# Storing the projected sums of a gated stage in three transfers in three successive strips, instead of in one

## Chip, core and metric

The kernel runs on one core of one Trainium2 chip. The core has TensorE (PE; its weight loads are shown as PEld), VectorE (DVE), ScalarE (ACT), GpSimd (POOL) and SyncE (SP), which computes nothing here and issues the DMA transfers. The metric is device time in microseconds (us) of one execution.

## What is computed

Four layers, each of the form x = x + f(groupnorm(x)), on x of shape (4, 48, 256, 256): an attention over channels, two layers of recurrent sweeps, and a gated feed-forward layer with a filter on 8 by 8 patches. The change touches the last layer alone, which the reference computes as

```python
h = jnp.einsum('bchw,oc->bohw', x, w_in)
h = jax.lax.conv_general_dilated(h, w_dw, window_strides=(1, 1), padding='SAME', feature_group_count=2 * HID, ...)
x1, x2 = jnp.split(h, 2, axis=1)
h = jax.nn.gelu(x1, approximate=False) * x2
y = jnp.einsum('bchw,oc->bohw', h, w_out)
...
f = jnp.fft.rfft2(yp.astype(jnp.float32)) * fft_w
```

The gated stage of the kernel (`gated_phase`, tiles with the prefix `gf_`) makes y, the projected sums, and stores it to a DRAM tensor `mixed`. The stage behind it (`filter_phase`, prefix `fi_`) reads `mixed` and does the filter.

## The kernel before

The gated stage walks over 4 batches of 32 strips of 8 image rows, 128 strips in all (numbered 0 to 127 here; a batch border lies between strips 31 and 32, 63 and 64, 95 and 96).

For a strip, ACT normalises rows, POOL makes sums of rows (line 944), ACT rounds them to a high part (`full_high`, line 914), and POOL subtracts to get the low part (`full_low`, line 950). Each part is then copied on the chip by three transfers that SP issues (lines 847 to 849), into the upper partitions of `full_high` or `full_low` and into `left`. There are two buffers (slots) of each, so the copies of a strip are made while the PE is at the strip before.

The PE then does 120 matmuls on the strip (line 1480): in each run of five, the first two read the high part, the third the low part, the last two `left`. It waits for the high copies before the first of them and for the low copies before the third. A strip has two halves of three tiles, 20 matmuls to a tile. The DVE takes each tile out of PSUM (lines 1542 to 1550), ACT does the gelu, the DVE multiplies (lines 1563 and 1564). Behind the first half of a strip the PE projects the strip before it (lines 1463 and 1464, 32 matmuls), and the DVE copies these sums to `stage` (line 1522, `move`, semaphore `moved`). The last strip of a batch has no strip behind it in the batch, so its own projection and its copies follow it at once.

`stage` holds four strips (`QS = 4`) in each of two buffers, which a store of 128 x 96 x 32 floats takes to `mixed`. There are 8 stores to a batch (`QB`), 32 in all. Before the DVE writes a buffer again it waits until the store that reads it has landed.

SP works through one list in order, and waits where the list says so (`hold`). For strip u of a batch it waits for the high part and issues its three copies, then the same for the low part. Behind each even strip it also waits until ACT has normalised the rows, and issues the load of new rows (`gf_raw`, line 820). In the kernel before, the stores are part of that list at these places:

```python
if hb >= 4 and hb % 2 == 0:
    store(b, hb // 2 - 2)
```

so that stores 0 to 5 of a batch stand behind the copies of strips 8, 12, 16, 20, 24 and 28 and ahead of the load there, and

```python
store(b, QB - 2)
store(b, QB - 1)
```

stand behind strip 31, ahead of the first copies of the next batch. Store 7 waits for the DVE's copies of strip 31. The list is a loop over three batches and one copy of the body for the last.

Of the kernel before, what the change touches and what calls it, by code (L numbers as in the profile page):

```python
# [24 lines left out]
B, C, H, W = 4, 48, 256, 256  # L25
# [738 lines left out]
NSTRIP = H // STRIP  # L764
# [3 lines left out]
LEAD = 2  # L768


class RowStream:
# [62 lines left out]
        if after_batch:  # L834
            after_batch(B - 1)

    def sync_batch(self, sp, b, before_load, between, last):

        n = self.rows * PITCH - 1
        for u in range(NSTRIP):  # L840

            for q, made, done in (("high", self.rounded, self.next_high), ("low", self.rest, self.next_low)):
                self.ph.hold(sp, made, AHEAD + NSTRIP * b + u + 1)
                full = self.full[q][u % self.slots][:, :, :].rearrange("p r j -> p (r j)").bitcast(F32)
                left = self.left[u % self.slots][:, :, :].rearrange("p r j -> p (r j)").bitcast(F32)
                at = 0 if q == "high" else LEFT
                sp.dma_start(full[C2:128, 0:n], full[0:128 - C2, 1:n + 1]).then_inc(done[u % self.slots], 16)
                sp.dma_start(left[at + C - (128 - C2):at + LEFT, 1:n + 1], full[C:C2, 0:n]).then_inc(done[u % self.slots], 16)
                sp.dma_start(left[at:at + C - (128 - C2), 0:n], full[128 - C2:C, 1:n + 1]).then_inc(done[u % self.slots], 16)

            if u % 2 == 0:
                before_load(b, u // 2)
                if u // 2 + LEAD < NB:
                    self.load(sp, b, u // 2 + LEAD)
                elif not last:
                    self.load(sp, b + 1, u // 2 + LEAD - NB)
            elif between:
                between(b, u // 2)

    def wait_normed(self, sp, b, hb):  # L860
        self.ph.hold(sp, self.normed, NB * b + hb + 1)
# [531 lines left out]
def gated_phase(nc, p, src, scale, shift, mixed):  # L1393
# [6 lines left out]
    with Phase(nc, "gf") as ph:  # L1400
# [5 lines left out]
        rs = RowStream(nc, ph, src, scale, shift, 2 * len(TILES))  # L1406
# [11 lines left out]
        stage = [ph.sb(f"stage{k}", [128, NC, G * QS]) for k in range(2)]  # L1418
        taken, gelued, gated, mid = ph.sem("taken"), ph.sem("gelued"), ph.sem("gated"), ph.sem("mid")
        projected, moved = ph.sem("projected"), ph.sem("moved")  # L1420
        w_in, zeroed = ph.sem("w_in"), ph.sem("zeroed")
        stored = [ph.sem(f"stored{k}") for k in range(2)]
# [4 lines left out]
        @block.sync  # L1427
        def _(sp):
            sp.dma_start(w_out[:, :, :], p["w_out"]).then_inc(w_in, 16)
            def store(b, q):  # L1430
                ph.hold(sp, moved, 2 + 2 * NSTRIP * b + 2 * QS * (q + 1))
                sp.dma_start(mixed[:, :, bass.ds(QB * b + q, 1), :].rearrange("p m q n -> p m (q n)"),
                             stage[q % 2][:, :, :]).then_inc(stored[q % 2], 16)

            def before_load(b, hb):
                rs.wait_normed(sp, b, hb)
                if hb >= 4 and hb % 2 == 0:
                    store(b, hb // 2 - 2)

            def last_stores(b):  # L1440
                store(b, QB - 2)
                store(b, QB - 1)

            rs.sync(sp, before_load, last_stores)
            for k in range(2):
                sp.wait_ge(stored[k], 16 + 16 * QB * B // 2)

        @block.gpsimd
        def _(pool):
# [62 lines left out]
        @block.vector  # L1512
        def _(dve):
            def move(b, s):

                q, sq = s // QS, s % QS
                if sq == 0:
                    dve.wait_ge(stored[q % 2], 16 * (QB // 2 * b + q // 2 + 1))
                out = stage[q % 2][:, :, :].rearrange("p m (g s) -> p g m s", s=QS)
                for j in range(2):  # L1520
                    dve.wait_ge(projected, 4 + 2 * NSTRIP * b + 2 * s + j + 1)
                    nc.vector.tensor_copy(out[:, 4 * j:4 * j + 4, :, sq],
                                          px_sum[j][:, 0:4 * NC].rearrange("p (g m) -> p g m", g=4)).then_inc(moved, 1)

            for k in range(2):
                nc.vector.memset(hid_c[k][0:64, :, :], 0.0).then_inc(zeroed, 1)
            dve.sem_inc(taken, 3)
            dve.sem_inc(gated, 4)
            dve.sem_inc(projected, 4)
            dve.sem_inc(moved, 2)  # L1530
            for k in range(2):
                dve.sem_inc(stored[k], 16)
            with dve.Fori(0, B) as b:
                for h in range(NH):
                    k, u, j = h % 2, h // 2, h % 2
                    for n, tile in enumerate(TILES):
                        out = {0: x_a[k], 1: x_b, 2: x_c[k]}[tile]
                        v = 3 * NH * b + 3 * h + n
                        m = [four[tile][t // 2][:, (t % 2) * HN:(t % 2 + 1) * HN] for t in range(4)]
                        rs.wait_conved(dve, b, 3 * h + n)  # L1540
                        dve.wait_ge(taken, 3 + v)
                        nc.vector.tensor_copy(second[:, :], m[2]).then_inc(mid, 1)
                        dve.wait_ge(mid, 2 * v + 1)
                        nc.vector.tensor_tensor(both[:, 0, :], m[1], second[:, :], ALU.add)
                        nc.vector.tensor_tensor(both[:, 1, :], m[1], second[:, :], ALU.subtract).then_inc(mid, 1)
                        dve.wait_ge(mid, 2 * v + 2)

                        dve.wait_ge(gated, 2 + NH * b + h + (2 if tile == 1 else 1))
                        nc.vector.tensor_tensor(out[:, 0, :], both[:, 0, :], m[0], ALU.add)
                        nc.vector.tensor_tensor(out[:, 1, :], both[:, 1, :], m[3], ALU.subtract).then_inc(taken, 1)  # L1550
                    dve.wait_ge(projected, 2 * NSTRIP * b + 2 * u + 2)

                    def hid(t, lo, hp):
                        w = t[u % 2][lo:128, :, :].rearrange("p g (w h x) -> p (g w) h x", w=2, h=2)[:, :, hp]
                        return w.rearrange("p a (i j) -> p i a j", j=HALF)[:, 2 * j:2 * j + 2]

                    def px(t, lo, hp):
                        return t[lo:128, hp, :].rearrange("p (i a j) -> p i a j", i=2, j=HALF)

                    dve.wait_ge(gelued, 2 * NH * b + 2 * h + 2)  # L1560
                    dve.wait_ge(taken, 3 + 3 * NH * b + 3 * h + 3)
                    for hp in range(2):
                        nc.vector.tensor_tensor(hid(hid_c, 64, hp), px(gelu_c[k], 64, hp), px(x_c[k], 64, hp), ALU.mult)
                        last = nc.vector.tensor_tensor(hid(hid_a, 0, hp), px(x_a[k], 0, hp), px(x_b, 0, hp), ALU.mult)  # L1564
                    last.then_inc(gated, 1)
                    if j == 0 and u:
                        move(b, u - 1)
                move(b, NSTRIP - 1)


QS = 4
QB = NSTRIP // QS

# [4 lines left out]
def filter_phase(nc, p, mixed, patches, out):  # L1580
# [6 lines left out]
    with Phase(nc, "fi") as ph:  # L1587
# [94 lines left out]
        def _(dve):  # L1682
# [6 lines left out]
            def add(i, k):  # L1689
# [3 lines left out]
                for n in range(QN):  # L1693
                    po, half = n // 2, n % 2
                    dve.wait_ge(filtered, 2 * QN + QN * c + n + 1)
                    for bb in range(2):
                        b = 2 * half + bb
                        r = res[k][:, po, :].rearrange("p (g b q s) -> p b q g s", g=W // 32, b=B, q=QB)[:, b]
                        z = sums[n][:, bb * 256:bb * 256 + 256].rearrange("p (q g s) -> p q g s", q=QB, g=W // 32)
# [158 lines left out]
```

## Time and profile before

| | us |
|---|---|
| median of 3 runs | 11473.8 (11467.65 to 11477.14) |
| span of the profiled execution | 11476.0 |
| the gated stage in it, from the first to the last of its strips' matmuls | 8497.4 to 11025.4 |

The profiled execution was taken on the same core and has no other time than its span, which is 2.2 us above the median. Times in the rows below are counted from the start of that span. "Granted clock" (PEclk) is the share of the full TensorE clock that the chip granted; 1.00 is 2.4 GHz and 0.50 is 1.2 GHz. PE times overlap, since matmuls are pipelined: what counts is from the start of one to the start of the next.

### The profile page before, as it was taken

Reading aid. Unit: us, or ns where it says so; the run is one execution under the profiler, and the core shown is the slowest. Engines: PE = TensorE matmul, PEld = TensorE weight load, DVE = VectorE, ACT = ScalarE, POOL = GpSimd, SP = SyncE. Lnnn points to the kernel's source line nnn. Section 1 sums busy time; section 2 is a strip of 40 time slices with the busy share of each in tenths; the row PEclk is TensorE's granted clock in tenths of the full one; section 3 lists DMA queues with packets and bytes.
Section 4 is the critical chain, followed back from the end, with each engine's and each line's share of the span. In section 5 each row is a group of like instructions: output and inputs, shape, how many; then the busy total and the mean of one; then the engine's idle time right before and its main releaser. Section 6 shows DMA issues by size and latency. Waiting matters only on the chain. (4 is left out here: it accounts for less than half of the span.)

```text
span 11476.0 us, 229342 instructions
## 1 busy us (share of the span) xinstructions
PE 10327.3 (90%) x76604; PEld 9507.3 (83%) x76604; DVE 7582.3 (66%) x19436; ACT 3280.8 (29%) x3654; POOL 5475.9 (48%) x5025
## 2 busy tenths in 40 slices
PE   0899998788889998999899998999959899998989
PEld 0899998555579998998799998988859899898964
DVE  6444544222268886878778877866668788787854
ACT  0222222322222451024321550056533233222310
POOL 0777774333345554555455554554434454444410
PEclk9999999999999999999999999987779999999999
DMA  8888885999966467779765568789957777776779
GB/s 180 165 160 157 156 154 106 195 198 194 194 155 175 132 175 165 175 164 215 171 165 154 156 165 174 177 183 220 211 114 127 116 123 118 123 124 114 126 216 362
DMA packets 1563267, 1910.07 MB, mean 166 GB/s; under 512 B 843434, under 2 KB 1434128, under 8 KB 1471888
## 3 DMA queue, kind: packets, MB, share of 16 engines
q1 hardware_dynamic: 1562512, 1900.86, 76.5%
q8 instruction: 370, 6.06, 0.2%
q14 instruction: 385, 3.15, 0.1%
HBM read 781.57 MB, written 578.81 MB: 119 GB/s over the span
## 5 line engine op out<-in xcount | busy, mean ns | idle before, releaser
L745 POOL TENSOR_TENSOR rl_wide<-rl_wide,rl_state 96x512 f32<-96x512 f32 x510 | 818.9, 1606 | 770.5 <-ACT rl_state L659 770.5
L277 PE MATMUL du_sum<-du_high,sw_down_high 96*96 96x256 f32 x6132 | 1080.3, 285 | 60.5 <-DVE du_high L339 33.0
L277 PE MATMUL du_sum<-du_low,sw_down_high 96*96 96x256 f32 x6132 | 1114.9, 290 | 0.1
L277 PE MATMUL du_sum<-du_high,sw_down_low 96*96 96x256 f32 x6132 | 1072.3, 283 | 0.0
L1480 PE MATMUL gf_four<-gf_full_high,l_w_hid_full_high 128*128 128x256 f32 x3072 | 894.9, 291 | 114.7 <-DMA gf_left<-gf_full_high 114.7
L1480 PE MATMUL gf_four<-gf_full_low,l_w_hid_full_high 128*128 128x256 f32 x3072 | 883.7, 288 | 79.8 <-DMA gf_left<-gf_full_low 79.7
L944 POOL TENSOR_TENSOR gf_sums<-gf_block 96x520 f32<-96x520 f32 x512 | 602.7, 1207 | 687.3 <-DVE gf_hid_a L1564 680.9
L950 POOL TENSOR_TENSOR gf_full_low<-gf_sums,gf_full_high 96x2080 fp32r<-96x2080 f32 x128 | 595.3, 4651 | 635.7 <-DVE gf_hid_a L1564 630.7
L277 PEld LDWEIGHTS du_sum<-du_high,sw_down_high 96*96 96x96 f32 x6132 | 825.4, 163 | 68.8 <-DVE du_high L339 34.8
L1480 PE MATMUL gf_four<-gf_full_high,l_w_hid_full_low 128*128 128x256 f32 x3072 | 882.3, 287 | 0.0
L1480 PE MATMUL gf_four<-gf_left,l_w_hid_left_twice 128*128 128x256 f32 x3072 | 880.9, 287 | 0.0
L350 POOL TENSOR_TENSOR du_low<-du_lines,du_high 96x128 fp32r<-96x128 f32 (+1 forms) x1024 | 617.0, 603 | 552.6 <-DVE du_lines L340 552.6
L1480 PE MATMUL gf_four<-gf_left,l_w_hid_left_low 128*128 128x256 f32 x3072 | 879.0, 286 | 0.0
L350 POOL TENSOR_TENSOR rl_low<-rl_lines,rl_high 96x128 fp32r<-96x128 f32 (+1 forms) x1024 | 616.5, 602 | 548.8 <-DVE rl_lines L340 548.8
L350 POOL TENSOR_TENSOR du_low<-du_state,du_high 96x128 fp32r<-96x128 f32 x1020 | 614.9, 603 | 518.7 <-DVE du_state L340 518.7
L652 ACT COPY rl_sum<-rl_lines 96x512 f32<-96x512 f32 x510 | 303.0, 594 | 1853.0 <-PE rl_sum L286 1852.6
L277 PEld LDWEIGHTS du_sum<-du_high,sw_down_low 96*96 96x96 f32 x6132 | 827.0, 163 | 0.0
L277 PEld LDWEIGHTS du_sum<-du_low,sw_down_high 96*96 96x96 f32 x6132 | 791.5, 163 | 36.4 <-issue 0.5
L950 POOL TENSOR_TENSOR qk_full_low<-qk_sums,qk_full_high 96x2080 fp32r<-96x2080 f32 x128 | 595.4, 4652 | 394.5 <-ACT qk_full_high L914 394.5
L453 ACT COPY du_wide<-du_state 96x512 f32<-96x512 f32 x510 | 622.7, 1221 | 509.7 <-DVE du_state L340 509.7
L950 POOL TENSOR_TENSOR va_full_low<-va_block,va_full_high 96x1300 fp32r<-96x1300 f32 x128 | 381.0, 2999 | 766.1 <-ACT va_full_high L914 766.1
L1383 DVE TENSOR_TENSOR va_raw<-va_sum,va_raw 96x512 f32<-96x512 f32 x256 | 175.8, 687 | 819.7 <-PE va_sum L1357 819.7
(219 smaller groups left out, 29994.6 us busy)
## 6 DMA issues: line engine op xcount, KB each, us to landing
du_wide<-x SPq DMA_DIRECT2D x32, 3072.0 KB, 17.0
up<-du_wide SPq DMA_DIRECT2D x32, 3072.0 KB, 20.9
rl_wide<-up SPq DMA_DIRECT2D x128, 768.0 KB, 15.9
rl_wide<-x SPq DMA_DIRECT2D x128, 768.0 KB, 16.6
x<-rl_wide SPq DMA_DIRECT2D x128, 768.0 KB, 13.5
down<-du_lines SPq DMA_DIRECT2D x28, 3072.0 KB, 23.8
du_lines<-down SPq DMA_DIRECT2D x28, 3072.0 KB, 16.4
right<-rl_lines SPq DMA_DIRECT2D x28, 3072.0 KB, 23.4
```

The lines of the kernel that those rows point to most:

```text
L277: mm = self.nc.tensor.matmul(self.half_line(r, c), w[0:kk, k, :], x[0:kk, (r - 1) % RING, 2 * c:2 * c + 2, k:k + PAIRS], start=(n == 0 and ...
L350: self.nc.gpsimd.tensor_tensor(self.low_of(r, 2 * c, nb), state[:, 0:nb], self.high_of(r, 2 * c, nb), ALU.subtract)\
L453: nc.scalar.copy(result(k, r), by_sub_block(state[:, (TURN + r) % DEPTH])).then_inc(placed, 1)
L652: nc.scalar.copy(ch.line(t), lines[n % 2][:, at].rearrange("p b n -> p (b n)")).then_inc(ch.filled, 1)
L745: nc.gpsimd.tensor_tensor(at, at, by_sub_block(row), ALU.add).then_inc(placed, 1)
L944: last = g.tensor_tensor(self.sums4[:, 4 * t:4 * t + 4, :], d[x], d[y], op)
L950: g.tensor_tensor(self.full["low"][u % self.slots][0:C2, :, :], rows, self.full["high"][u % self.slots][0:C2, :, :], ALU.subtract).then_in ...
L1383: nc.vector.tensor_tensor(v, sums[g % 4][0:C2, :].rearrange("p (i k j) -> p i k j", i=4, j=HALF), v, ALU.add).then_inc(added, 1)
L1480: mm = nc.tensor.matmul(four[tile][t // 2][:, (t % 2) * HN:(t % 2 + 1) * HN], w[0:k, t, 128 * tile:128 * tile + 128], px[0:k, 4 * t + 2 * ...
```

## The change

Each store is made in three parts of 32 of the 96 columns (`PART`). Store n of the whole stage (0 to 31) is issued in parts behind the strips 4n + 6, 4n + 7 and 4n + 8 of the whole stage, and behind the load, where that strip has one. For stores 6 and 7 of a batch that reaches into the next batch: the parts of store 6 stand behind strips 30, 31 and (next batch) 0, those of store 7 behind strips 2, 3 and 4 of the next batch. The semaphore counts go up threefold. SP's list is now written out for all four batches.

```diff
+    def sync_strips(self, sp, before_load, after_strip):
...
+        for hb in range(LEAD):
+            self.load(sp, 0, hb)
+        for b in range(B):
+            self.sync_batch(sp, b, before_load, None, b == B - 1, after_strip)
...
             elif between:
                 between(b, u // 2)
+            if after_strip:
+                after_strip(NSTRIP * b + u)
...
-            def store(b, q):
-                ph.hold(sp, moved, 2 + 2 * NSTRIP * b + 2 * QS * (q + 1))
-                sp.dma_start(mixed[:, :, bass.ds(QB * b + q, 1), :].rearrange("p m q n -> p m (q n)"),
-                             stage[q % 2][:, :, :]).then_inc(stored[q % 2], 16)
-
-            def before_load(b, hb):
-                rs.wait_normed(sp, b, hb)
-                if hb >= 4 and hb % 2 == 0:
-                    store(b, hb // 2 - 2)
-
-            def last_stores(b):
-                store(b, QB - 2)
-                store(b, QB - 1)
-
-            rs.sync(sp, before_load, last_stores)
+            def store(n, part):
+
+                ph.hold(sp, moved, 2 + 2 * QS * (n + 1))
+                m = slice(part * PART, part * PART + PART)
+                sp.dma_start(mixed[:, m, n, :], stage[n % 2][:, m, :]).then_inc(stored[n % 2], 16)
+
+            def store_after(strip):
+
+                n, part = (strip - STORE_FROM) // QS, (strip - STORE_FROM) % QS
+                if n >= 0 and part < PARTS:
+                    store(n, part)
+
+            rs.sync_strips(sp, lambda b, hb: rs.wait_normed(sp, b, hb), store_after)
+            for strip in range(NSTRIP * B, NSTRIP * B + STORE_FROM + QS):
+                if (strip - STORE_FROM) // QS < QB * B:
+                    store_after(strip)
...
-                    dve.wait_ge(stored[q % 2], 16 * (QB // 2 * b + q // 2 + 1))
+                    dve.wait_ge(stored[q % 2], 16 * PARTS * (QB // 2 * b + q // 2 + 1))
...
+PARTS = 3
+PART = 2 * C // PARTS
+STORE_FROM = 6
```

Two places in SP's list, which is what the change moves. The first is inside a batch. Before, behind the low copies of strip 8 (the rows of L847 to L849 are the copies of a strip, high and then low, `ISA` is a wait):

```order
L847 DMA gf_full_low<-gf_full_low 32x2079
L848 DMA gf_left<-gf_full_low 48x2079
L849 DMA gf_left<-gf_full_low 16x2079
L74 ISA x2
L1432 ISA
L1432 DMA mixed<-gf_stage 12288x1x32
L820 ISA
L820 DMA gf_raw<-x 96x32x64
L74 ISA
L847 DMA gf_full_high<-gf_full_high 32x2079
```

Now, from the load behind strip 6, through the first part of store 0 and the copies of strip 7, to its second part:

```order
L820 DMA gf_raw<-x 96x32x64
L1445 DMA mixed<-gf_stage 128x32x32
L856 DMA gf_full_high<-gf_full_high 32x2079
L857 DMA gf_left<-gf_full_high 48x2079
L858 DMA gf_left<-gf_full_high 16x2079
L856 DMA gf_full_low<-gf_full_low 32x2079
L857 DMA gf_left<-gf_full_low 48x2079
L858 DMA gf_left<-gf_full_low 16x2079
L1445 DMA mixed<-gf_stage 128x32x32
```

One transfer of 12288 rows of 32 floats ahead of the load has become three of 4096 such rows, each with the copies of a strip between it and the next, and the load goes first. The second place is the batch border. Before, from the low copies of strip 31 to the high copies of the next batch's first strip:

```order
L849 DMA gf_left<-gf_full_low 16x2079
L74 ISA
L1432 ISA
L1432 DMA mixed<-gf_stage 12288x1x32
L74 ISA
L1432 ISA
L1432 DMA mixed<-gf_stage 12288x1x32
L829 REGISTER_ALU
L829 COMPARE_AND_BRANCH
L847 DMA gf_full_high<-gf_full_high 32x2079
```

Now, from the second part of store 6 behind strip 31, over the border, to the third part behind strip 32 and the high copies of strip 33:

```order
L1445 DMA mixed<-gf_stage 128x32x32
L856 DMA gf_full_high<-gf_full_high 32x2079
L857 DMA gf_left<-gf_full_high 48x2079
L858 DMA gf_left<-gf_full_high 16x2079
L856 DMA gf_full_low<-gf_full_low 32x2079
L857 DMA gf_left<-gf_full_low 48x2079
L858 DMA gf_left<-gf_full_low 16x2079
L820 DMA gf_raw<-x 96x32x64
L1445 DMA mixed<-gf_stage 128x32x32
L856 DMA gf_full_high<-gf_full_high 32x2079
```

Between the copies of strip 31 and those of strip 32 stood both last stores, the second with its wait for the DVE; now one part of store 6 stands there, and store 7 comes two strips later. The other engines' instructions are the same and in the same order.

## Rows read from the trace of the kernel before

**Rows 1.** The page's first line.

```profile
span 11476.0 us, 229342 instructions
```

**Rows 2.** Waits from 8480 to 11040: engine, line, releaser; total us, times, longest.

```profile
PE gf_four L1480 <- DMA gf_left<-gf_full_high: 114.7, 15, 44.7
...
PE gf_four L1480 <- DMA gf_left<-gf_full_low: 79.7, 28, 4.6
```

**Rows 3.** Busy time by stretch (start:end, length, engines, PEclk, DMA share, GB/s).

```profile
8518.80:8645.10 126.30, 126.30 (x1067) 126.30 (x1066) 114.26 (x283) 39.16 (x48) 67.68 (x37) 1.00 0.66 114
8645.10:9090.30 445.20, 424.27 (x3498) 422.42 (x3497) 373.97 (x920) 134.49 (x163) 215.33 (x115) 0.98 0.77 126
9286.10:9728.70 442.60, 422.87 (x3498) 421.02 (x3497) 374.01 (x920) 134.52 (x163) 215.43 (x115) 0.98 0.77 127
9924.60:10373.30 448.70, 428.19 (x3498) 426.14 (x3497) 373.95 (x920) 134.50 (x163) 215.24 (x115) 0.97 0.76 125
10569.00:11007.50 438.50, 424.24 (x3499) 422.99 (x3499) 373.67 (x921) 129.13 (x156) 210.69 (x111) 0.98 0.75 125
```

**Rows 4.** Timeline of SP around store 5 of batch 0: start, length, issue.

```profile
9025.68 0.99 SPq L1432 DMA_DIRECT2D mixed<-gf_stage  x1
9026.87 11.42 SPq L820 DMA_DIRECT2D gf_raw<-x  x1
9038.50 2.65 SPq L847 DMA_DIRECT2D gf_full_high<-gf_full_high  x1
...
9045.36 0.59 SPq L849 DMA_DIRECT2D gf_left<-gf_full_low  x1
```

**Rows 5.** DMA issues from 9041 to 9046: last low copy of strip 29, us to landing.

```profile
gf_left<-gf_full_low SPq DMA_DIRECT2D x1, 129.9 KB, 7.7
```

**Rows 6.** Timeline of the PE in strip 29: the first matmul of the low part.

```profile
9053.07 0.58 PE L1480 MATMUL gf_four<-gf_full_low,l_w_hid_full_high 128*128 128x256 f32 x1 [2.30 <-DMA gf_left<-gf_full_low]
```

**Rows 7.** Last low copy of strip 31: SP's issue, and (DMA, 9076 to 9083) its landing.

```profile
9082.59 0.60 SPq L849 DMA_DIRECT2D gf_left<-gf_full_low  x1
...
gf_left<-gf_full_low SPq DMA_DIRECT2D x1, 129.9 KB, 5.8
```

**Rows 8.** Timeline of the PE: first matmul of strip 31.

```profile
9090.33 0.28 PE L1480 MATMUL gf_four<-gf_full_high,l_w_hid_full_high 128*128 128x256 f32 x1
```

**Rows 9.** Stretch in which a store has the DMA engines to itself (last: GB/s).

```profile
9122.00:9131.00 9.00, 0.00 (x0) 0.00 (x0) 0.00 (x0) 0.00 (x0) 0.00 (x0) 0.50 0.92 147
```

**Rows 10.** Waits of SP's queue from 8480 to 11040.

```profile
SPq L75 <- DVE gf_stage L1522: 140.3, 4, 35.5
```

**Rows 11.** Timeline of the PE at the border of batches 0 and 1.

```profile
9118.42 0.39 PE L1464 MATMUL gf_px_sum<-gf_w_out,gf_hid_c 128*128 128x96 f32 x2
9137.84 0.58 PE L1480 MATMUL gf_four<-gf_full_high,l_w_hid_full_high 128*128 128x256 f32 x1 [19.04 <-DMA gf_left<-gf_full_high]
```

**Rows 12.** Timeline of the DVE at that border.

```profile
9118.84 0.80 DVE L1522 COPY gf_stage<-gf_px_sum 128x384 f32<-128x384 f32 x1 [1.58 <-PE gf_px_sum L1464]
9147.09 0.42 DVE L1542 COPY gf_second<-gf_four 128x256 f32<-128x256 f32 x1 [27.45 <-PE gf_four L1480]
```

**Rows 13.** Timeline of SP at that border.

```profile
9119.90 0.62 SPq L1432 DMA_DIRECT2D mixed<-gf_stage  x1
9123.74 7.56 SPq L847 DMA_DIRECT2D gf_full_high<-gf_full_high  x1
```

**Rows 14.** Timelines of ACT and POOL ahead of that border.

```profile
9090.89 1.91 ACT L914 CAST gf_full_high<-gf_sums 96x2080 fp32r<-96x2080 f32 x1
...
9112.73 4.58 POOL L950 TENSOR_TENSOR gf_full_low<-gf_sums,gf_full_high 96x2080 fp32r<-96x2080 f32 x1 [4.97 <-DVE gf_hid_a L1564]
```

**Rows 15.** Timeline of SP at the stage's end, and (DMA view) the landing of a small load.

```profile
11037.43 0.60 SPq L1432 DMA_DIRECT2D mixed<-gf_stage  x1
11051.26 0.34 SPq L1623 DMA_DIRECT2D fi_wave_in<-in_wave_in  x1
...
gf_w_out<-in_w_out SPq DMA_DIRECT2D x1, 96.0 KB, 2.1
```

More of the change, by code:

```diff
@@ L835, in sync, with sync_batch @@
             after_batch(B - 1)
-    def sync_batch(self, sp, b, before_load, between, last):
+    def sync_strips(self, sp, before_load, after_strip):
[3 more added lines that the diff above has]
+            self.sync_batch(sp, b, before_load, None, b == B - 1, after_strip)
+    def sync_batch(self, sp, b, before_load, between, last, after_strip=None):
         n = self.rows * PITCH - 1
@@ L1429, in _ @@
             sp.dma_start(w_out[:, :, :], p["w_out"]).then_inc(w_in, 16)
-            def store(b, q):
-                ph.hold(sp, moved, 2 + 2 * NSTRIP * b + 2 * QS * (q + 1))
-                sp.dma_start(mixed[:, :, bass.ds(QB * b + q, 1), :].rearrange("p m q n -> p m (q n)"),
-                             stage[q % 2][:, :, :]).then_inc(stored[q % 2], 16)
-            def before_load(b, hb):
-                rs.wait_normed(sp, b, hb)
-                if hb >= 4 and hb % 2 == 0:
-                    store(b, hb // 2 - 2)
-            def last_stores(b):
-                store(b, QB - 2)
-                store(b, QB - 1)
-            rs.sync(sp, before_load, last_stores)
+            def store(n, part):
[10 more added lines that the diff above has]
+                    store_after(strip)
             for k in range(2):
-                sp.wait_ge(stored[k], 16 + 16 * QB * B // 2)
+                sp.wait_ge(stored[k], 16 * PARTS * (1 + QB * B // 2))
         @block.gpsimd
@@ L1531, in _ @@
             for k in range(2):
-                dve.sem_inc(stored[k], 16)
+                dve.sem_inc(stored[k], 16 * PARTS)
             with dve.Fori(0, B) as b:
```

## The prediction

> **What bounds the kernel now.** I read the page's first line for the span [rows 1], then the waits of the gated stage, then its busy time by stretch, then the timelines of SP, PE and DVE at one store and at one batch border. The waits show that the PE stands still for two things only, the high and the low copies [rows 2]; 44.7 us of the 114.7 is the fill of the first strip, which the change leaves as it is. The stretch from 8518.8 to 8645.1 is strips 1 to 7, which have no store near them: 7 strips in 126.3 us, 18.04 us each, PE busy throughout at a granted clock of 1.00 [rows 3]. There the PE itself is the bound: a strip is 120 + 32 matmuls, 152, so one takes 18.04 / 152 = 0.119 us. DVE is busy 114.26 of the 126.30 us and has some room. So a strip without disturbance costs 18.04 us, and what lies above that is to be had.
>
> **Where the stage lies above it: the stores inside a batch.** The other four stretches of [rows 3] are each 23 strips (23 x 152 = 3496 matmuls, the rows count 3498 or 3499), strips 8 to 30 of each batch, in which six stores stand. They take 445.2 + 442.6 + 448.7 + 438.5 = 1775.0 us, where 92 strips of 18.04 us are 1659.9. The excess is 115.1 us for 24 stores, 4.8 us each. Their granted clock is 0.97 or 0.98.
>
> How it comes about is seen at store 5 of batch 0. SP issues the store at 9025.68 and then the load, whose issue takes 11.42 us because the store is still being worked off. The high copies of strip 29 therefore start at 9038.50 and its last low copy at 9045.36 [rows 4]; that lands 7.7 us later, at 9053.1 [rows 5], and the PE starts the low part at 9053.07 after 2.30 us of waiting [rows 6]. In strip 31, which has the same load ahead of its copies but no store, the last low copy is issued at 9082.59 and lands at 9088.4 [rows 7]; the PE starts that strip at 9090.33 [rows 8] and wants the low part two matmuls later, at 9090.57. In strip 29 the matmul before the low part ended at 9053.07 - 2.30 = 9050.77 and was 0.28 us long, so the low part was due 0.12 us behind its start, at 9050.6. So without a store the low copies are 2.2 us early, and with one 2.5 us late: a full store moves them by 4.7 us. That 2.30 us of waiting costs 4.8 us of time is explained by the wait for the high copies in part of the cases [rows 2], and by the clock: after a wait the rows show matmuls at the lower level.
>
> **And at the borders.** SP waits four times for the DVE's copies to `stage`, 140.3 us in all, 35.5 at most [rows 10]: three borders and the end. Store 7 of a batch stands ahead of the copies of the next batch's first strip, and waits for copies that come last in the batch. At the first border the PE ends its projection at about 9118.7 and stands still for 19.04 us [rows 11]; the DVE ends its copies at 9119.64 and gets its next tile after 27.45 us [rows 12]. SP issues the store at 9119.90, and only then the high copies, with 7.56 us for the first issue, behind the store's rows [rows 13]. What they copy had long been made: ACT rounded the high part of strip 32 at 9090.89 to 9092.80, and at 9112.73 to 9117.31 POOL was making the low part of strip 33 [rows 14].
>
> **The change, part by part.**
>
> *The store in three parts.* With the DMA engines to itself a store moves at 147 GB/s [rows 9]: 1.573 MB (1536 KB) take 10.7 us, so a part 3.6 us, if its rows cost the same. No row shows a part. A full store of 10.7 us made the low copies 4.7 us later, so 6.0 us of it lay in time in which the queue would have stood idle. A part of 3.6 us fits in these 6.0 with 2.4 to spare, and the low copies have 2.2 us more. The PE would wait only if a part took more than 6.0 + 2.2 = 8.2 us. The load is now ahead of the part, which is the same sum for the copies behind both. Where a strip has a part and no load there is more room still. Bounds of the term: nothing gained, if a part costs like a store, and 115.1 us; I take 115.1, since the part is nearer to no store (3.6 of 10.7 us, and under the 6.0 that are absorbed).
>
> *Store 7 of a batch moved two strips on.* SP now reaches it behind strip 34. The DVE's copies of strip 31 that it waits for end at 9119.64 [rows 12], while SP is at strip 33's copies no sooner than POOL's 9117.31 [rows 14], and a strip later at 34: the wait is over when SP comes. What was queued behind the wait was the copies of strips 32 and 33. The high copies of strip 32 can now go from 9092.80, 26 us ahead of 9118.7, and even strip 33's low part is there before it [rows 14]. What stays of the border: the PE goes on at 9118.7, the first tile takes 20 x 0.119 = 2.4 us and 0.3 us to come out, so the DVE starts at 9121.4 instead of 9147.09, 25.7 us sooner. Three borders: 77.1 us. Bounds: 0, if something else is late, and 27.45 x 3 = 82.4. What is late next is the DVE's own projection of the last strip, which is no part of the change.
>
> *The buffers.* A buffer is free once its third part has landed. The parts of store n end behind strip 4n + 8's copies, which SP makes while the PE is at strip 4n + 7; the DVE writes that buffer again in strip 4n + 9. That is over a strip, 18 us, of cover against 3.6 us and a landing; without it the DVE would wait, and the PE behind it. I cost it at nothing.
>
> *The list written out.* SP has more instructions, none of them waited for. In the kernel before, the last batch is already written out, and its stretch is the shortest of the four, 438.5 us [rows 3]. Nothing.
>
> *The end.* The last store goes out as three issues behind the same wait. Before, it is issued at 11037.43 and the next stage's first load comes at 11051.26 [rows 15]. The rows moved are the same, with two transfers more; between 0 and 2 x 2.1 = 4.2 us, the landing of a small transfer [rows 15] twice. I take 0.5, near the lower end, as SP's issue is 0.60 us and the three need not wait for each other.
>
> The Trainium skill speaks against the change (DMA: Bandwidth & Descriptors, Rules for kernel authors): for bandwidth it asks for a megabyte or more in a transfer and for gathering small ones into large; a part is 512 KB. By it the end would be nearer to the 4.2 us, and the forecast some 4 us higher. No run shown so far has parts, so the rows neither bear it out nor contradict it.
>
> **Sum.** 11476.0 - 115.1 - 77.1 + 0.5 = 11284.3 against the profiled execution, which lies 2.2 us above the median of the runs; so 11282 us.
>
> **Rivals.**
>
> 1. *Some waits inside the batches stay.* If the DMA queue takes longer to get from the part to the copies than the bytes say, the low copies behind a load and a part come late: the 7.56 us of one issue in [rows 13] show that a store holds up what is issued behind it. For it: only 2.2 us of earliness. Against: the 6.0 us absorbed. If half of the excess stays, 11282 + 57.6 = 11340.
>
> 2. *The border's wait goes to another.* If the copies of strip 32 or 33 are late for a reason that the store's wait hides now (ACT, POOL, rows of the next batch), the border keeps its 25.7 us: 11282 + 77 = 11359. Against it stand the times in [rows 14], all ahead of 9118.7.
>
> 3. *Slower: a part costs like a whole store.* If what a transfer costs lay in the transfer and not in its rows, each part with a load ahead would bring the 4.8 us that a store brings now. There are 59 such strips (of 64 even strips with a part, 5 have no load any more, at the end of the last batch): 59 x 4.8 = 283 us in place of 115.1, so 11282 + 283 = 11565. It decides from 191.7 / 59 = 3.2 us a strip, which on a line from none at 8.2 us to 4.8 at 10.7 is a part of 9.9 us. Against: 12288 rows at 147 GB/s are time by rows. The Trainium skill's rule above (DMA: Bandwidth & Descriptors, Rules for kernel authors) points this way.
>
> 4. *Nothing changes:* SP would reach the last store before the DVE's copies again and wait as before. The times under the second part say otherwise. 11474.
>
> **How the numbers follow.** Forecast 0.75 (its own range 11272 to 11300, from 82.4 instead of 77.1 and a little of the half clock behind the waits below, to 4.2 us at the end and 10% of the excess staying above), rival 1 0.12, rival 2 0.08, rival 3 0.03, rival 4 0.02. A measurement here tells about 0.2%, 23 us, from no change. Faster is the forecast and rivals 1 and 2, 0.95; same is rival 4, 0.02; slower rival 3, 0.03. The range goes from 11266 to 11332, which takes in the forecast and the nearer half of rival 1 and of rival 2 (a border only partly gained), some 0.8.
>
> **What would show it.** In the profile after, the stretches of 23 strips would be near 415 us at a clock of 1.00; the PE would have one wait for high copies, the 44.7 us at the start, and hardly any for low ones beyond the first strip's; SP's wait for `gf_stage` would be once, at the end, and not four times; the DVE's longest wait at a border would be about 4 us, for the projection. Parts would land in some 6 to 11 us, counted from issue with the load ahead. I am wrong if the low copies still come after the PE's third matmul, or if a new wait of 19 us stands at the border under another name.

## The result and the profile after

| | us |
|---|---|
| before, median of 4 runs | 11475.47 (11467.65 to 11487.59) |
| changed, median of 4 runs | 11299.66 (11284.2 to 11309.99) |
| ratio | 0.984, 95% interval 0.9827 to 0.9855 |

The change makes the kernel 1.6% faster. The forecast was 11282 us, the range 11266 to 11332. The profiled execution of the changed kernel (the page's first line) is 181.2 us shorter than that of before [rows 1]:

```profile
span 11294.8 us, 229055 instructions
```

**Where the time came from.** The first matmul of the gated stage and the next stage's first load bound the stage. In the changed kernel they stand at 8506.00 (timeline of the PE) and 10872.23 (timeline of SP):

```profile
8506.00 0.58 PE L1492 MATMUL gf_four<-gf_full_high,l_w_hid_full_high 128*128 128x256 f32 x1 [44.54 <-DMA gf_left<-gf_full_high]
```

```profile
10858.70 7.38 SPq L1445 DMA_DIRECT2D mixed<-gf_stage  x3
...
10872.23 0.35 SPq L1638 DMA_DIRECT2D fi_wave_in<-in_wave_in  x1
```

So the stage took 2366.2 us, where it took 11051.26 - 8497.4 = 2553.9 us before: 187.7 us less, within 4 of the forecast's 191.7. The stages ahead, which the change leaves as they were, ended 8.6 us later in this execution (8506.0 against 8497.4), and what lies behind the stage was 2.2 us shorter: -187.7 + 8.6 - 2.2 = -181.3. The last store is issued 13.5 us ahead of the next stage's load, 13.8 us before [rows 15].

**Inside the batches** the excess is gone. The same stretches as in [rows 3], strips 1 to 7 and four times strips 8 to 30 (start:end, length, engines, PEclk, DMA share, GB/s):

```profile
8527.00:8653.30 126.30, 126.30 (x1067) 126.30 (x1066) 114.45 (x283) 39.11 (x47) 67.72 (x37) 1.00 0.72 121
8653.30:9068.10 414.80, 414.80 (x3498) 414.80 (x3497) 373.00 (x920) 133.99 (x163) 215.35 (x115) 1.00 0.84 134
9242.10:9657.10 415.00, 415.00 (x3500) 415.00 (x3499) 373.19 (x921) 133.99 (x163) 215.34 (x115) 1.00 0.84 134
9828.50:10243.30 414.80, 414.80 (x3498) 414.80 (x3497) 372.99 (x920) 133.99 (x163) 215.37 (x115) 1.00 0.84 134
10415.00:10830.00 415.00, 415.00 (x3500) 415.00 (x3499) 373.11 (x921) 128.59 (x156) 210.58 (x111) 1.00 0.81 131
```

The four add up to 1659.6 us, against 1775.0 before and 1659.9 for 92 undisturbed strips. The PE is busy in every microsecond of them, at a granted clock of 1.00 instead of 0.97 and 0.98. The waits had cost time twice, as the prediction argued: by [rows 3] the PE was busy for 1699.6 of the 1775.0 us, so 75.4 of the 115.4 us were idle time, and the other 40.0 are the same matmuls taking 1699.6 us in place of 1659.6 at the lower clock. The DMA share rose from 0.75 to 0.77 to 0.81 to 0.84, since the same rows move in less time. The stage's waits of the PE say the same (total us, times, longest):

```profile
PE gf_four L1492 <- DMA gf_left<-gf_full_high: 44.5, 1, 44.5
...
PE gf_four L1492 <- DMA gf_left<-gf_full_low: 4.9, 2, 4.6
PE gf_four L1492 <- issue: 3.9, 3, 2.9
```

One wait for high copies is left, the fill at the start, and of 79.7 us for low copies 4.9 [rows 2]. New is "issue": three times, once at each border.

How a part passes is seen behind strip 6 in SP's timeline (start, length, issue):

```profile
8610.16 1.36 SPq L820 DMA_DIRECT2D gf_raw<-x  x1
8611.64 6.15 SPq L1445 DMA_DIRECT2D mixed<-gf_stage  x1
8619.77 1.70 SPq L856 DMA_DIRECT2D gf_full_high<-gf_full_high  x1
...
8628.60 0.95 SPq L1445 DMA_DIRECT2D mixed<-gf_stage  x1
```

The part's issue is held for 6.15 us behind the load, but nobody waits for it, and the high copies behind it go out in 1.70 us. Over the stage a part lands 10.9 us after its issue (DMA issues, KB each, median us to landing):

```profile
mixed<-gf_stage SPq DMA_DIRECT2D x96, 512.0 KB, 10.9
```

**At the borders** something stayed. SP's wait for the DVE's copies occurs once, at the end, where it came four times [rows 10] (waits of SP's queue in the stage):

```profile
SPq L75 <- DVE gf_stage L1534: 30.0, 1, 30.0
```

The PE stands still for 2.88 us instead of 19.04 [rows 11] (timeline, first border; the projection, which itself waits for the DVE's last tile, then the next batch's first matmul):

```profile
9090.48 0.46 PE L1475 MATMUL gf_px_sum<-gf_w_out,gf_hid_a 128*128 128x96 f32 x2 [4.14 <-DVE gf_hid_a L1576]
...
9095.52 0.39 PE L1476 MATMUL gf_px_sum<-gf_w_out,gf_hid_c 128*128 128x96 f32 x2
9098.79 0.58 PE L1492 MATMUL gf_four<-gf_full_high,l_w_hid_full_high 128*128 128x256 f32 x1 [2.88 <-issue]
```

and the DVE is idle for 6.80 us instead of 27.45 [rows 12] (timeline, first border):

```profile
9095.95 0.80 DVE L1534 COPY gf_stage<-gf_px_sum 128x384 f32<-128x384 f32 x1 [1.65 <-PE gf_px_sum L1476]
...
9103.55 0.42 DVE L1554 COPY gf_second<-gf_four 128x256 f32<-128x256 f32 x1 [6.80 <-PE gf_four L1492]
```

The prediction had 27.45 - 25.7 = 1.8 us there. At the second border the DVE's idle time is 4.90 us and is itself put down to "issue", not to the PE. From the first matmul of strip 31 to the first of strip 33, two undisturbed strips take 36.09 us; the three borders lay 33.1, 33.0 and 33.4 us above it before and lie 11.8, 8.8 and 8.8 above it now. That is 70.1 us gained, where 77.1 were forecast.

### The profile page after: what moved, and what is told of

The parts are those of the page before. It is cut to its first block and busy times, and to the rows that moved or that the text cites. A ratio compares the mean times of both kernels' runs of the same rounds, so it can differ in the third digit from the quotient of the medians.

```text
span 11294.8 us, 229055 instructions
## 1 busy us (share of the span) xinstructions
PE 10265.1 (91%) x76604; PEld 9461.6 (84%) x76604; DVE 7576.1 (67%) x19436; ACT 3278.5 (29%) x3654; POOL 5470.2 (48%) x5025
## 5 line engine op out<-in xcount | busy, mean ns | idle before, releaser
L277 PE MATMUL du_sum<-du_high,sw_down_high 96*96 96x256 f32 x6132 | 1082.8, 285 | 61.0 <-DVE du_high L339 33.1
L277 PEld LDWEIGHTS du_sum<-du_high,sw_down_high 96*96 96x96 f32 x6132 | 827.7, 164 | 69.7 <-DVE du_high L339 34.9
```

The lines of the kernel that those rows point to most:

```text
L277: mm = self.nc.tensor.matmul(self.half_line(r, c), w[0:kk, k, :], x[0:kk, (r - 1) % RING, 2 * c:2 * c + 2, k:k + PAIRS], start=(n == 0 and ...
```

## The experiments

Each kernel is the changed one with the edit shown. Since the stages ahead vary from run to run, the kernels are compared by the gated stage (first matmul to the next stage's first load), by its excess inside the batches (strips above 18.04 us, borders left out) and by its borders, as just defined. The repeat of the changed kernel stands in the table for how well the stage repeats.

| kernel | stage, us | in-batch excess | borders | time, us |
|---|---|---|---|---|
| before | 2553.9 | 115.9 | 33.1, 33.0, 33.4 | 11475.5 |
| changed | 2366.2 | 0.2 | 11.8, 8.8, 8.8 | 11299.7 |
| changed, again | 2365.9 | 0 | 10.3, 9.5, 9.5 | 11283.6 |
| one transfer, moved | 2508.8 | 132.8 | 12.2, 13.2, 12.2 | 11442.1 |
| parts, old border | 2435.0 | 0.1 | 32.9, 31.8, 32.0 | 11356.6 |
| three at once | 2534.3 | 167.7 | 8.1, 10.2, 10.2 | 11454.3 |
| three quarters and a quarter | 2419.9 | 53.6 | 9.2, 9.7, 9.2 | 11378.1 |
| two halves | 2362.4 | 0.4 | 7.8, 8.7, 7.5 | 11308.6 |
| DVE's loop written out | 2366.0 | 0 | 10.5, 9.5, 9.4 | 11324.4 |
| PE's loop written out | 2362.6 | 0.4 | 8.5, 8.8, 6.1 | 11291.2 |
| both written out | 2355.4 | 0 | 5.9, 6.6, 6.6 | 11279.3 |
| and the projection carried | 2335.8 | 0 | 0, 0, 0 | 11270.9 |

Times are medians of 4 and 5 runs for the first three and the last, of one run for the others. Behind the first two rows they come from three other sessions, in which the kernel before took 11496.6 us (one transfer, old border, three at once, three quarters), 11488.1 (halves and the loops) and 11480.2 (the repeat and the last). An excess below 1 us counts as none.

**One transfer, moved.** The parts undone, the place kept: behind the load, free of the border.

```diff
-PARTS = 3
+PARTS = 1
-STORE_FROM = 6
+STORE_FROM = 8
```

> Each store in one transfer again, but behind the load and never ahead of a batch's first copies (behind strip 4n + 8). Theory (a store that holds the queue for over 8.2 us ahead of a strip's copies makes the PE wait, the border's wait was SP's): the borders stay as in the changed kernel, about 10 us above two plain strips each, and each store that has a load ahead of it, 29 of them, costs 4.8 us again: 139 us more than the changed kernel, a profiled span near 11434. Rival (putting the load ahead of the store was what gained inside the batches): no wait at the stores, a span near 11295.

Measured: the borders are near those of the changed kernel (37.6 us in all, against 29.4, and 99.5 before), and the excess inside the batches is all there, even 17 us more of it. Strips 33 to 62 (30 strips, 541.3 us undisturbed) in the windows view, and the waits of the stage:

```profile
9148.80:9725.90 577.10, 553.19 (x4562) 551.51 (x4562) 489.14 (x1203) 173.06 (x210) 282.96 (x152) 0.98 0.77 124
```

```profile
PE gf_four L1492 <- DMA gf_left<-gf_full_low: 92.0, 27, 4.6
```

That the load now goes ahead of the store is not what helped; a whole store ahead of a strip's copies costs some 5 us wherever the load stands (132.8 us for 26 waits, the 27th being the first strip's).

**Parts, old border.** The place undone, the parts kept: stores 6 and 7 of a batch stand behind strip 31 again, ahead of the next batch's copies.

```diff
-                if n >= 0 and part < PARTS:
+                if n >= 0 and part < PARTS and n % QB < QB - 2:
                     store(n, part)
+                if strip % NSTRIP == NSTRIP - 1:
+                    for n in (QB * (strip // NSTRIP) + QB - 2, QB * (strip // NSTRIP) + QB - 1):
+                        for part in range(PARTS):
+                            store(n, part)
```

> Three parts inside the batches as in the changed kernel, but stores 6 and 7 of a batch again between strip 31 and the next batch's first copies, in three parts each. Theory: no wait inside the batches, strips 31 and 32 together again 33 us above two plain strips instead of 10: 70 us more than the changed kernel, a span near 11365. Rival (parts of a third let the border's copies through): less than 20 us more, a span under 11315.

Measured: no excess inside the batches, and the borders as before. SP waits four times again, and the PE's stop at the border has its old name (waits of SP's queue; timeline of the PE):

```profile
SPq L75 <- DVE gf_stage L1535: 106.2, 4, 27.1
```

```profile
9108.01 0.58 PE L1493 MATMUL gf_four<-gf_full_high,l_w_hid_full_high 128*128 128x256 f32 x1 [18.67 <-DMA gf_left<-gf_full_high]
```

With the kernel before and the changed one, the two make a square: the parts alone take 118.9 us from the stage, the place alone 45.1, both together 187.7. The two terms of the forecast are two causes. They add up to 164.0. Of the 23.7 us between, 16.9 are the excess inside the batches, which the moved whole store makes larger (26 strips at 5.1 us in place of 24 stores at 4.8), and some 5 are borders. This kernel has SP's list written out like the changed one, so writing it out is not what freed the borders.

**Three at once.** The parts kept as transfers, but all three behind one strip.

```diff
-                if n >= 0 and part < PARTS:
-                    store(n, part)
+                if n >= 0 and part == 0:
+                    for part in range(PARTS):
+                        store(n, part)
-STORE_FROM = 6
+STORE_FROM = 8
```

> Each store in three transfers, but all three behind one strip (4n + 8), so the bytes are in three transfers and not spread over strips. Theory: the same as one transfer, 4.8 us for each of 29 stores with a load ahead, 139 us more than the changed kernel, a span near 11434. Rival (smaller transfers are what helps): as the changed kernel, near 11295.

Measured: the stage is 168.1 us longer than the changed kernel's, where 139 were expected, and 25.5 us longer than with one transfer in the same place. Inside the batches it is 34.9 us longer, some 0.7 us for each of the two transfers more ahead of 26 strips; the borders are 9.2 us shorter. The PE's waits for the low copies are longer (waits of the stage):

```profile
PE gf_four L1493 <- DMA gf_left<-gf_full_low: 111.2, 27, 5.2
```

So smaller transfers are no help in themselves. What helps is that a strip's copies go between them. The Trainium skill (DMA: Bandwidth & Descriptors, Rules for kernel authors) asks for large transfers; this run agrees in direction, with 0.7 us a transfer, and the changed kernel shows the other side, 96 smaller ones in a stage that is 187.7 us shorter.

**Three quarters and a quarter.** Two parts of 72 and 24 columns, to test the sum's threshold of 8.2 us: 72 of 96 columns are 8.0 us of rows at the rate of [rows 9].

```diff
-                m = slice(part * PART, part * PART + PART)
+                m = slice(0, 72) if part == 0 else slice(72, 96)
-PARTS = 3
+PARTS = 2
```

> Two parts, of 72 and of 24 columns, the larger behind the load. The larger takes 8.0 us at 147 GB/s. Theory: just under the 8.2 us at which the PE begins to wait, so 0 to 0.5 us a store, a span of 11295 to 11310. Rival (the loss goes with the bytes from the first byte on): three quarters of 4.8 us for 29 stores, 104 us more, a span near 11400.

Measured: 53.6 us of excess, 2.0 us for each of the 27 strips inside the batches that follow a load and a large part (0.8 to 4.4). The expectation missed, and the rival's 104 us did not come either. Behind strip 10, one of the dearer places, the issue of the high copies is held for 5.95 us, in place of 1.70, and the low copies follow late (timeline of SP, then of the PE):

```profile
8715.18 5.95 SPq L856 DMA_DIRECT2D gf_full_high<-gf_full_high  x1
...
8722.53 1.45 SPq L856 DMA_DIRECT2D gf_full_low<-gf_full_low  x1
...
8724.78 1.37 SPq L858 DMA_DIRECT2D gf_left<-gf_full_low  x1
```

```profile
8733.42 0.39 PE L1492 MATMUL gf_four<-gf_full_low,l_w_hid_full_high 128*128 128x256 f32 x1 [2.37 <-DMA gf_left<-gf_full_low]
```

The threshold was set too high. On a line from 2.0 us at 8.0 to the 5.1 of the whole store behind the load (one transfer, moved) at 10.7, a part begins to cost at about 6.3 us, an estimate.

**Two halves**, 48 columns each, 5.35 us of rows.

```diff
-PARTS = 3
+PARTS = 2
```

> Two parts of 48 columns, the first behind the load: 5.3 us of the queue at 147 GB/s. The 72 columns of three_quarters (8.0 us) put the low copies 3.7 us later, whole_moved (10.7 us) 5.4 us. Theory (late by as much as the store is over what the queue absorbs, 4.3 to 5.3 us by these two): the low copies 0 to 1 us later, inside their 1.8 us, and no wait inside the batches, as with thirds. Rival (loss from the first byte on): about half of what a whole store costs, 2 us for each of 29, some 60 us more in the stage.

Measured: no excess. Strips 33 to 62 in the windows view are 541.4 us, at the full clock:

```profile
9129.90:9671.30 541.40, 541.36 (x4562) 541.15 (x4561) 487.46 (x1203) 173.19 (x210) 283.22 (x152) 1.00 0.85 135
```

Halves would have done as well: the stage is 3.8 us shorter than with thirds. The threshold lies between 5.35 and 8.0 us.

The landing times in these traces say the same. Inside the batches a strip's last low copy lands 2.0 us before the PE wants it (0.24 us behind the strip's first matmul) where only a load stands ahead of the strip's copies, and also where a load and a third do. Behind a load and a half it is 0.9 us early, behind a load and three quarters 1.5 us late, behind a load and a whole store 3.4 us late (medians, against the strip's start without its wait for high copies). Between a half and three quarters a line crosses zero at 6.3 us too. Rows and bytes grow together in all these kernels, so which of the two sets the threshold is not shown.

**Three kernels for the border.** The "issue" that the profile shows on the PE and on the DVE at a border is where both turn round in their loop over batches. Each loop alone was written out, then both; the first is the DVE's (line 1545 of the changed kernel), the second the PE's (line 1481).

```diff
-            with dve.Fori(0, B) as b:
+            for b in range(B):
```

```diff
-            with pe.Fori(0, B) as b:
+            for b in range(B):
```

> The changed kernel with the DVE's loop over batches written out; PE's loop stays. What is left at a border is 8.8 to 11.8 us above two plain strips, where 6.5 were expected. Theory (the DVE's turn of its loop keeps it from its first tile for 4.9 us): the DVE's idle time before the first tile of a batch falls from 4.9 or 6.8 us to 2 to 5, whatever the PE's turn leaves, and 1 to 2 us a border are gained. Rival (the DVE waits for the PE alone): unchanged.

> The changed kernel with the PE's loop over batches written out; the DVE's loop stays. Theory: the PE's idle time of 0.3 to 2.9 us between the last projection and the first matmul of a batch, shown as issue, goes; the DVE still idles 4.9 us before its first tile; every border then costs about 8.8 us. Rival (the PE waits for data): the idle time stays.

> The changed kernel with both loops written out. Theory: the DVE gets its first tile 1.8 us after its last copy, a border costs the 6.5 us of the projection of a batch's last strip alone, 9 to 10 us less than the changed kernel in the stage. Rival (something else is late at a border): 8 us or more at each border as before.

Measured: the DVE's idle time ahead of the first tile of the next batch, from its timeline at the first border, is 6.80 us in the changed kernel and 5.51 with the DVE's loop written out. It then waits for the PE, which has its turn to make:

```profile
9129.56 0.42 DVE L1554 COPY gf_second<-gf_four 128x256 f32<-128x256 f32 x1 [5.51 <-PE gf_four L1492]
```

With the PE's loop written out the PE no longer stops, but the DVE still makes its own turn:

```profile
9100.58 0.42 DVE L1554 COPY gf_second<-gf_four 128x256 f32<-128x256 f32 x1 [5.04 <-issue]
```

With both written out, 1.58 us are left, close to the forecast's 1.8:

```profile
9090.69 0.42 DVE L1554 COPY gf_second<-gf_four 128x256 f32<-128x256 f32 x1 [1.58 <-PE gf_four L1492]
```

Each turn is in part hidden behind the other. One alone brings 0.2 us (DVE) or 3.6 us (PE) in the stage, both 10.8. For the DVE's loop alone 1 to 2 us a border were expected; the borders stay at 29.4 us in all, so there its rival held, that the DVE waits for the PE.

**The projection carried.** With both loops written out, the last strip's projection and copies can go into the next batch's first strip, as those of every other strip do. That takes away the PE's 4.14 us of waiting for the DVE's last tile too.

```diff
-                project(b, NSTRIP - 1)
+                    elif j == 0 and b:
+                        project(b - 1, NSTRIP - 1)
+            project(B - 1, NSTRIP - 1)
...
-                move(b, NSTRIP - 1)
+                    elif j == 0 and b:
+                        move(b - 1, NSTRIP - 1)
+            move(B - 1, NSTRIP - 1)
```

> Both loops written out, and the projection of a batch's last strip with its copies carried into the first strip of the next batch, behind its first half, as for every other strip. Theory (what is left at a border is that projection, 6.5 us, once the loops' turns are gone): strips 31 and 32 together take 36.1 us like any two strips, the stage's strips lie 19 us below the kernel with both loops written out and 29 below the changed kernel, about 0.25% of the time: a median of 11265 to 11275 where the changed kernel has 11300. Rival (the border costs something that neither loop nor projection is): 5 us or more stay at each border.

> The changed kernel as it is, beside carried on the same chip, so that the two can be compared: 11285 to 11310.

Measured: the borders are gone, the DVE takes its next tile without a gap (its timeline at the first border):

```profile
9106.30 0.42 DVE L1556 COPY gf_second<-gf_four 128x256 f32<-128x256 f32 x1
```

What a border cost can now be divided. From the first matmul of strip 31 to that of strip 33, at the first border (windows view: before, changed, both loops written out, projection carried):

```profile
9090.30:9159.50 69.20, 41.90 (x307) 41.24 (x306) 31.78 (x79) 12.81 (x15) 16.53 (x9) 0.75 0.61 96
9068.10:9116.00 47.90, 40.88 (x306) 40.52 (x305) 31.73 (x79) 12.81 (x15) 16.48 (x9) 0.89 0.56 96
9060.60:9102.50 41.90, 37.94 (x306) 37.73 (x305) 31.97 (x78) 12.63 (x15) 16.54 (x9) 0.96 0.67 109
9084.20:9120.30 36.10, 36.10 (x306) 36.10 (x306) 32.49 (x80) 12.84 (x16) 18.74 (x10) 1.00 0.78 127
```

The PE is idle for 27.3, 7.0, 4.0 and 0 us, and the same matmuls take 5.8, 4.8, 1.8 and 0 us longer than the last row's 36.10, at a granted clock of 0.75, 0.89, 0.96 and 1.00.

The stage is 30.1 us shorter than in the repeat (2335.8 against 2365.9). Against the kernel before, in five rounds, the carried kernel stands at 0.981 (0.9796 to 0.9824) and the changed kernel at 0.9838 (0.9822 to 0.9854). Those intervals just overlap: in whole executions the 30 us are half hidden in the scatter of the stages ahead, which in the profiled pair took 29.7 us more with the carried kernel (8521.8 against 8492.1 at the stage's first matmul). The gain in the stage is shown; in the median it is 12.7 us.

## Why the prediction came true, point by point

**The store in parts: right, mechanism and size.** Forecast 115.1 us, measured 1775.0 - 1659.6 = 115.4. Alone, the parts do it (parts, old border), and without them it stays (one transfer, moved). That a part would be absorbed was right; the limit that the prediction gave for it, 6.0 + 2.2 = 8.2 us, was not. The step that failed there is "A full store of 10.7 us made the low copies 4.7 us later, so 6.0 us of it lay in time in which the queue would have stood idle". It took one store, store 5 of batch 0, for all, and that is one of the milder: over the stores inside the batches of the kernel before, the low copies land between 2.0 and 5.4 us late, 3.4 at the median, not 2.5. Nor is what is absorbed a fixed amount. Against the 2.0 us of earliness behind a load alone, a whole store puts the copies 5.4 us later (before and moved alike, so the order of load and store is the same sum, as the prediction said), three quarters 3.5 and a half 1.1. So 5.3, 4.5 and 4.2 us of 10.7, 8.0 and 5.35 are absorbed. Parts of 8.0 us cost 2.0 us each, and the limit is near 6.3. It did not matter at 3.6 us.

**The border: right cause, a term too large by 7 us.** The wait of SP went, and the copies of strip 32 were in time. The step "the PE goes on at 9118.7 ... so the DVE starts at 9121.4" failed: it took the engines to be ready as soon as their data were. Both had a turn of their batch loop to make. Before, it presumably lay under the 19.04 and 27.45 us of waiting, where no row shows it. With both turns taken away the DVE's idle time is 1.58 us, as the step had it. The prediction named the projection as what is late next; that was there before and now (4.1 us of the PE's time at each border), and accounts for the rest: with it carried, no border is left. Of the 29.4 us of the three borders, the turns are 10.3 (29.4 less 19.1) and the projection 19.1. The lower clock behind a wait, for which the forecast of the border had no term, is part of it: 4.8 us of the first border's 11.8.

**The end: nothing, or less.** 0.5 us more forecast, 0.3 less measured.

**The buffers and the list written out: nothing, as costed.** The DVE has no wait for a store's landing in the stage.

**The rivals.** Rival 1's way of going wrong exists, and the part of 72 columns shows it; at 32 columns it is absent. Rival 2 holds in part, 7 of its 77 us, with loop turns in place of late copies. Rival 3 falls: a transfer's own cost is some 0.7 us, not 4.8, and in the changed kernel none of it is on the PE's path. Rival 4 falls with SP's four waits that became one.

**What is left between forecast and result.** The profiled execution lies 10.5 us above the sum made for it (11294.8 against 11284.3): 8.6 by the later start of the stage, 4.0 in the stage, less 2.2 behind it. Of the stage's 4.0, the borders are 7.0 too dear, and the end, the first strips and the excess a little cheaper. The median of the four runs is another 4.9 us above that span (2.1 of it is what this run's time has over its span); that of the repeat's five runs is 11283.6, within 2 us of the forecast. Two medians of the same kernel 16 us apart say that how near either lies to 11282 is in part luck: the forecast has no term for the scatter of the stages ahead. The stage, 187.7 us against 191.7, is the better test.

## What to carry to other kernels

A large transfer that shares a queue with copies for which an engine will wait should be cut until a piece no longer makes them late (here between 5.35 and 8.0 us of rows), with the urgent copies issued between the pieces; cutting it without spreading it made this stage longer. A transfer that waits for late work should stand in the list behind all that is already ready. When a long wait is removed, look for what is left on every engine: here two loop turns, each of which hid part of the other, so that removing one alone brought 0.2 or 3.6 us of 10.8.

## What the runs showed of the hardware that was not expected

A turn of a loop over batches leaves the DVE without work for 3.3 to 5.0 us (where its idle time is put down to "issue", in the changed kernel and with the PE's loop written out) and the PE for 0.3 to 3.4 us; written out, both go. What in a turn takes the time stays open. The DMA view counts two instruction packets on q8 and four on q14 between 9088 and 9106 of the changed kernel, around its first border; whether the engines wait for them was not tested.

The unchanged stages ahead of the gated one differ by up to 40 us between executions of these kernels, which ran on more than one chip: its first matmul starts at 8492.1 in the repeat and at 8532.3 with the DVE's loop written out. The difference was not pursued, and its cause stays open; it is why the stage, which repeats within 0.3 us, was compared and not the whole.
